# Attention and relation edge passes of a two-layer graph network: chunk loops written out, attention rows weighed tile by tile on two engines

## Chip, cores and metric

The kernel runs on one NeuronCore of a Trainium2 chip. The metric is the device time of one execution in microseconds. The runs of the kernel before took 3088.58 us in the median of 3 (3087.09 to 3091.87).

## What is computed

A block of four layers over 3125 nodes with 256 features and 53125 edges, each added to a residual stream: graph attention, a mixture of experts, a relational graph network of two layers, and a second mixture of experts. The change touches the graph attention and the relational network. Cut to what matters:

```
# graph attention, 4 heads of 64 channels, on the layernormed x
h   = (x @ W.T).reshape(N, H, C)
a_s = einsum('nhc,hc->nh', h, att_src);  a_d = einsum('nhc,hc->nh', h, att_dst)
e   = leaky_relu(a_s[src] + a_d[dst], 0.2)
m   = segment_max(e, dst)                      # src, dst: the edges and one loop per node
p   = exp(e - m[dst])
out = segment_sum((p / (segment_sum(p, dst)[dst] + 1e-16))[:, :, None] * h[src], dst)
out = elu(out.reshape(N, H * C) + bias) + x
# relational network, twice
xt  = einsum('ni,rio->rno', x, W)              # 8 relations
x'  = segment_sum(relu(xt[edge_type, src] + b), dst)
```

## The kernel before

The edges are sorted by target and cut into tiles of 128. An edge pass handles SURE = 26 chunks of CK = 16 tiles. There are three such passes: `gat_pass` for the attention, and `edge_pass` for layers 0 and 1 of the relational network. In each, POOL gathers one row per edge from a table in HBM by one indirect DMA per tile (L715, L1073) into a ring of RING = 48 tiles, three chunks (SLOTS = 3). A gather into a used slot waits for the products that read it (`s_mm`).

In `gat_pass` a gathered row holds 256 features of `h` and 8 columns from D = 256 on, of which the score operations make the weights. For each tile the rows are multiplied by their 4 head weights (`weigh`, L931, four tiles in one VectorE operation), then TensorE multiplies them by the one-hot matrix of their targets (`hot`, 32 wide), which gives the sums of the tile's targets (`ga_A`, L842). ScalarE copies the sums of four tiles to SBUF (`ga_part`, L783), TensorE turns them (`ga_B`, L848), and VectorE adds each tile's 32 columns to `g.ACC` at the tile's first target (L961), after a rescale of one column (L948) for targets whose running maximum changed.

The weights of the next chunk are computed in the same walk. VectorE takes 16 steps (k = 0 to 15) in a chunk, written out in `sums`: each has the rescale, possibly a weighing, one piece of the next chunk's scores (`score`: one-hots at step 1, L874; scans at step 2, L879; L885 at step 3; L900 at step 7; L904 at step 8; the exponents at step 12, L916), and the add. The weighing of group k // 4 + 1 stands at steps 0, 4 and 8, that of the next chunk's first group at step 14. ScalarE's part is `copies`: after the copy of group k it takes its share of the next chunk's scores: copies of gathered columns (L745, L746, which wait for the gathers) and of node columns (L753 to L755) in group 0, peaks in group 1, the exponentials (L767, L769) in group 3. TensorE's is `products`, in the same order. The row that L900 makes is spread over the partitions by a product (L821) for L904.

The order of every queue is that of the program text. Waits are on semaphores; `s_w` counts weighings, and TensorE's products wait for it (L837), one count per group. `g.ACC` is zeroed by a VectorE memset of 128 x 9696 (L983) before the chunks. At the head of a chunk VectorE loads the 16 start columns of the tiles into registers (`load_starts`).

`each_chunk` (L627) runs a body for 24 chunks as a hardware loop of 8 iterations with 3 chunks each, and for the last 2 written out. It serves every engine of `gat_pass` and of `edge_pass` 1 except POOL, whose gathers are written out for all chunks. `table_chunks` (L987) does the same for `edge_pass` 0, whose walk also computes the next layer's table from finished nodes: 6 chunks written out, 6 iterations of 3, and 2 written out. In `edge_pass` ScalarE zeroes the sums by activations of 128 x 3232 (L1109), VectorE builds one-hots (L1199), splits columns of the sums into two parts (L1205, L1207) and adds (L1231). Behind SURE each function has a branch for unsorted edges, which isn't taken here.

## Time and profile before

| | |
|---|---|
| median of the runs | 3088.58 us (3087.09 to 3091.87) |
| profiled execution | 3088.74 us |
| its span in the trace | 3087.0 us |
| busy: PE, DVE, ACT, POOL | 1698.0, 1540.6, 815.6, 1435.4 us |
| mean granted TensorE clock | 0.683 |
| attention pass, first gather to last add | 98.4 to 700.0 us |
| relation pass 0, gathers | 1326.9 to 1849.3 us |
| relation pass 1, gathers | 1878.8 to 2398.7 us |

Times of the trace are microseconds from the span's start. A row of a timeline gives start, duration, engine, line, operation, what is written and read, the number of instructions, and in brackets how long the engine had stood idle and who ended that. "issue" is idle time in which the engine waited for nothing that the profile shows, register instructions and jumps among it. Engines are PE (TensorE), PEld (its weight loads), DVE (VectorE), ACT (ScalarE), POOL (GpSimd) and SP (the queue of most DMAs).

### The profile page before, as it was taken

The page shows a single profiled execution, that of the slowest core. Times are in us where ns is not written, and L with a number is a line of the kernel's source. Part 1 is how long each engine was busy: PE and PEld are TensorE (multiplying, and loading weights), DVE is VectorE, ACT ScalarE, POOL GpSimd, SP SyncE. Part 2 cuts the span into 40 slices and gives each one's busy share as a digit, 9 for nine tenths or more (in the row PEclk, how much of TensorE's full clock was granted, in tenths as well). Part 3 has the DMA queues.
Part 4 walks back from the last instruction along what each step waited for, and adds up shares of the span by engine and source line. Part 5 has one row for each costly group of instructions (what it writes and reads, how often), then busy time and mean ns, then how long its engine had stood idle before and what let it go on. Part 6 is the DMA issues. An engine that isn't in the chain of part 4 may idle for free. (4 is left out here: it accounts for less than half of the span.)

```text
span 3087.0 us, 39384 instructions
## 1 busy us (share of the span) xinstructions
PE 1698.0 (55%) x9758; PEld 1185.4 (38%) x9758; DVE 1540.6 (50%) x4112; ACT 815.6 (26%) x1881; POOL 1435.4 (46%) x1479
## 2 busy tenths in 40 slices
PE   3456565662469808935656664333333506898970
PEld 2233332331458706813333332010001505888860
DVE  4566666677346476523333332222221615787863
ACT  1111111112146404421111112000000105777750
POOL 0577777750200040067777774777777050000006
PEclk9655555555579958957888786555555557999995
DMA  3343333321244123544455553333333415555544
GB/s 108 99 104 103 102 103 102 103 68 52 81 169 149 38 70 112 195 147 145 149 156 158 159 157 108 105 105 105 104 105 106 144 77 194 182 173 171 194 140 121
DMA packets 246358, 383.12 MB, mean 124 GB/s; under 512 B 48348, under 2 KB 188178, under 8 KB 245897
## 3 DMA queue, kind: packets, MB, share of 16 engines
q0 software_dynamic: 70704, 196.84, 21.7%
q1 hardware_dynamic: 175464, 184.22, 17.8%
q8 instruction: 63, 1.03, 0.1%
q14 instruction: 127, 1.04, 0.1%
HBM read 285.37 MB, written 96.18 MB: 124 GB/s over the span
## 5 line engine op out<-in xcount | busy, mean ns | idle before, releaser
L1073 POOL DMA_INDIRECT ep_ring<-rel_table,relI x832 | 789.5, 949 | 300.7 <-issue 297.1
L1231 DVE TENSOR_TENSOR ACC<-ACC,ep_B 128x64 f32 x832 | 184.7, 222 | 750.6 <-PE ep_B L1178 657.7
L715 POOL DMA_INDIRECT ga_ring<-h_table,srcI x416 | 442.8, 1064 | 220.4 <-issue 220.4
L1168 PE MATMUL ep_A<-ep_ring,ep_hot 128*32 128x256 f32 x1664 | 200.3, 569 | 510.6 <-DMA ep_ring<-rel_table,relI 488.4
L1120 ACT ACTIVATE ep_part<-ep_A 128x256 f32<-128x256 f32 x208 | 79.7, 383 | 886.0 <-PE ep_A L1168 886.0
L1168 PEld LDWEIGHTS ep_A<-ep_ring,ep_hot 128*32 128x32 f32 x1664 | 40.1, 131 | 581.1 <-DMA ep_ring<-rel_table,relI 297.2
L1656 PE MATMUL ex_py<-ex_w_lo,ex_h_hi 128*128 128x256 f32 x720 | 213.3, 296 | 15.9 <-DVE ex_h_lo L1775 15.1
L1656 PE MATMUL ex_ph<-ex_x_lo,ex_w_hi 128*128 128x256 f32 (+1 forms) x592 | 189.7, 320 | 34.0 <-ACT ex_h_hi L1721 14.8
L1657 PE MATMUL ex_py<-ex_w_hi,ex_h_lo 128*128 128x256 f32 x720 | 204.3, 284 | 0.0
L1658 PE MATMUL ex_py<-ex_w_hi,ex_h_hi 128*128 128x256 f32 x720 | 204.0, 283 | 0.0
L1720 ACT ACTIVATE ex_hT<-ex_ph,ex_b1c 128x256 f32<-128x256 f32 (+1 forms) x296 | 154.3, 521 | 170.7 <-PE ex_ph L1658 169.7
L1775 DVE TENSOR_TENSOR ex_h_lo<-ex_hT,ex_h_hi 128x256 fp32r<-128x256 f32 (+1 forms) x296 | 142.2, 481 | 109.6 <-ACT ex_h_hi L1721 109.0
L1657 PE MATMUL ex_ph<-ex_x_hi,ex_w_lo 128*128 128x256 f32 (+1 forms) x592 | 185.3, 313 | 0.0
L1658 PE MATMUL ex_ph<-ex_x_hi,ex_w_hi 128*128 128x256 f32 (+1 forms) x592 | 184.6, 312 | 0.0
L1622 POOL DMA_DIRECT2D slots_out<-Y x19 | 13.8, 725 | 347.5 <-DVE Y L1786 334.2
L1178 PE MATMUL ep_B<-ident,ep_part 128*128 128x128 f32 x416 | 121.6, 389 | 65.9 <-ACT ep_part L1120 65.9
L1721 ACT ACTIVATE ex_h_hi<-ex_ph,ex_b1c 128x256 fp32r<-128x256 f32 (+1 forms) x296 | 153.9, 520 | 0.0
L1656 PEld LDWEIGHTS ex_py<-ex_w_lo,ex_h_hi 128*128 128x128 f32 x720 | 138.3, 192 | 29.5 <-DVE ex_h_lo L1775 27.7
L842 PE MATMUL ga_A<-ga_ring,ga_hot 128*32 128x264 f32 x832 | 116.1, 647 | 53.1 <-DVE ga_ring L931 53.1
L1622 POOL DMA_DIRECT2D slots_out<-Z x18 | 13.0, 723 | 271.5 <-DVE Z L1786 271.5
L1657 PEld LDWEIGHTS ex_py<-ex_w_hi,ex_h_lo 128*128 128x128 f32 x720 | 138.5, 192 | 1.6
L1658 PEld LDWEIGHTS ex_py<-ex_w_hi,ex_h_hi 128*128 128x128 f32 x720 | 138.3, 192 | 0.0
(347 smaller groups left out, 4011.2 us busy)
## 6 DMA issues: line engine op xcount, KB each, us to landing
Y<-in_L_ffn_W SPq DMA_DIRECT2D x30, 1024.0 KB
Z<-in_L_ffn_W SPq DMA_DIRECT2D x30, 1024.0 KB
rel_table<-rg_rows SPq DMA_DIRECT2D x25, 1024.0 KB
rel_table<-Z SPq DMA_DIRECT2D x25, 1024.0 KB
ep_ring<-rel_table,relI POOLq DMA_INDIRECT x832, 2.8
slots_in<-zrow SPq DMA_DIRECT2D x6, 2048.0 KB, 13.3
Y<-in_L_ffn_w SPq DMA_DIRECT2D x8, 1024.0 KB
Z<-in_L_ffn_w SPq DMA_DIRECT2D x8, 1024.0 KB
```

The lines of the kernel that those rows point to most:

```text
L715: pool.indirect_dma_start(ring[:, k, :], None, g.Htab, bass.IndirectOffsetOnAxis(g.srcI[:, tile:tile + 1], axis=0)).then_inc(s_g[k // CK], 16)
L842: ins = nc.tensor.matmul(ps_A[k % 2][j * WIN:(j + 1) * WIN, 0:HROW], hot[:, s, t, :], ring[:, s * CK + t, :], start=True, stop=True)
L1073: pool.indirect_dma_start(ring[:, k, :], None, table, bass.IndirectOffsetOnAxis(g.relI[:, tile:tile + 1], axis=0)).then_inc(s_g[k // 4], 16)
L1168: ins = nc.tensor.matmul(ps_A[k % 2][j * WIN:(j + 1) * WIN, 0:D], hot[:, s, 4 * k + j, :], ring[:, s * CK + 4 * k + j, :], start=True, sto ...
L1178: ins = nc.tensor.transpose(ps_B[k % 2][:, j * P:(j + 1) * P], part[:, k % 2, j * P:(j + 1) * P], g.ident[:])
L1231: dve.tensor_tensor(acc, acc, b[:, :, j * WIN:(j + 1) * WIN], ALU.add).then_inc(s_acc, 1)
L1656: nc.tensor.matmul(out, left[0], right[1], start=first, stop=False)
L1657: nc.tensor.matmul(out, left[1], right[0], start=False, stop=False)
L1658: return nc.tensor.matmul(out, left[0], right[0], start=False, stop=last)
L1720: nc.scalar.activation(hT[:, c % 2, :], ps_h[c % 2][:, 0:B], func, bias=bias).then_inc(s_act, 1)
L1721: nc.scalar.activation(h_hi[:, c, :], ps_h[c % 2][:, 0:B], func, bias=bias).then_inc(s_hh, 1)
L1775: dve.tensor_tensor(h_lo[:, c, :], hT[:, c % 2, :], h_hi[:, c, :], ALU.subtract).then_inc(s_hl, 1)
```

## The change

In all three passes the hardware loops over chunks are gone: `each_chunk` and `table_chunks` write out all 26 chunks. The branches for unsorted edges stay.

In `gat_pass`, `weigh` on VectorE takes one tile (128 x 256) instead of four. VectorE weighs tiles 0, 1 and 2 of each group, ScalarE weighs tile 3 with four activations of 128 x 64, one per head, whose scale is the head's weight column. VectorE's tiles stand at step 4q before the score piece (tile 0), after the add of step 4q (tile 2) and at step 4q + 1 before the score piece (tile 1); those of the next chunk's first group at step 13, after its add, and at step 14. ScalarE weighs the fourth tile of group k + 1 right behind the copy of group k, and that of the next chunk's first group behind the exponentials, with a wait on `s_p`. TensorE waits for three counts of `s_w` per group and one of the new `s_wa`. ScalarE zeroes the sums with three activations of 128 x 3232 at its start (`s_zero`), on which VectorE waits in place of its memset.

```diff
--- before.py
+++ after.py
@@ -629,10 +629,7 @@
 
     unsorted = eng.value_load(g.unsorted[0:1, 0:1], min_val=0, max_val=E)
     begin(0, 0)
-    with eng.Fori(0, (SURE - 1) // SLOTS) as i:
-        for s in range(SLOTS):
-            body(i * SLOTS + s, s, i, True)
-    for c in range((SURE - 1) // SLOTS * SLOTS, SURE):
+    for c in range(SURE):
         body(c, c % SLOTS, c // SLOTS, c < SURE - 1)
     with eng.If(unsorted > 0):
         begin(SURE, SURE % SLOTS)
@@ -687,7 +684,7 @@
         ps_L = ctx.enter_context(nc.psum_tensor("ga_L", [P, 512], F32))
         s_g = [g.sem(f"ga_gathered{k}") for k in range(SLOTS)]
         s_ld = [g.sem(f"ga_loaded{k}") for k in range(SLOTS)]
-        s_turn = g.sem("ga_turn"); s_set = g.sem("ga_set"); s_built = g.sem("ga_built")
+        s_turn = g.sem("ga_turn"); s_set = g.sem("ga_set"); s_built = g.sem("ga_built"); s_zero = g.sem("ga_zero")
         s_as = g.sem("ga_asrc"); s_hot = g.sem("ga_hot"); s_T = g.sem("ga_hot_turned"); s_hT = g.sem("ga_hotT")
         s_blk = g.sem("ga_blocks"); s_E = g.sem("ga_nodes"); s_nd = g.sem("ga_node_copied")
         s_R = g.sem("ga_rows"); s_sc = g.sem("ga_scanned"); s_M = g.sem("ga_peaks_turned"); s_pk = g.sem("ga_peaks")
@@ -695,7 +692,7 @@
         s_ze = g.sem("ga_exponents"); s_p = g.sem("ga_weights"); s_r = g.sem("ga_row"); s_S = g.sem("ga_row_spread")
         s_sl = g.sem("ga_fall"); s_pick = g.sem("ga_pick"); s_scl = g.sem("ga_scale")
         s_ch = g.sem("ga_chain")
-        s_w = g.sem("ga_weighed"); s_mm = g.sem("ga_products"); s_cp = g.sem("ga_parts"); s_tp = g.sem("ga_turned")
+        s_w = g.sem("ga_weighed"); s_wa = g.sem("ga_weighed_fourth"); s_mm = g.sem("ga_products"); s_cp = g.sem("ga_parts"); s_tp = g.sem("ga_turned")
         s_rs = g.sem("ga_rescaled"); s_acc = g.sem("ga_added")
         block = ctx.enter_context(nc.Block())
         heads = lambda ap: ap.rearrange("a t h -> a h t")
@@ -738,6 +735,8 @@
 
         @block.scalar
         def _(act):
+            for j in range(KA):
+                nc.scalar.activation(g.ACC[:, j, :].rearrange("p (a c) -> p a c", c=AW // 16), bcast(g.zrow[:, 0:AW // 16], 1, 16), ACT.Copy).then_inc(s_zero, 1)
             act.wait_ge(s_built, 1)
 
             def rows_in(c, s, i):
@@ -768,11 +767,21 @@
                 act.wait_ge(s_S, c + 1)
                 nc.scalar.activation(fall[:].rearrange("p t h -> p (t h)"), ps_L[:, 2 * RW:3 * RW], ACT.Exp).then_inc(s_sl, 1)
 
+            def weigh(c, s, k):
+
+                tile = ring[:, s * CK + 4 * k + 3, :]
+                for h in range(HEADS):
+                    part_h = tile[:, h * CH:(h + 1) * CH]
+                    ins = nc.scalar.activation(part_h, part_h, ACT.Copy, scale=tile[:, D + h:D + h + 1])
+                ins.then_inc(s_wa, 1)
+
             def begin(c, s):
                 rows_in(c, s, c // SLOTS)
                 nodes_in(c)
                 peaks_in(c)
                 weights(c, s)
+                act.wait_ge(s_p, c + 1)
+                weigh(c, s, 0)
 
             def copies(c, s, i, more):
                 n = (s + 1) % SLOTS
@@ -781,6 +790,8 @@
                     act.wait_ge(s_mm, c * G4 + (k + 1))
                     act.wait_ge(s_tp, c * G4 + (k + 1))
                     nc.scalar.activation(part[:, k % 2, 0:HROW], ps_A[k % 2][:, 0:HROW], ACT.Copy).then_inc(s_cp, 1)
+                    if k < G4 - 1:
+                        weigh(c, s, k + 1)
                     if more:
                         if k == 0:
                             rows_in(c + 1, n, i if n else i + 1)
@@ -789,6 +800,8 @@
                             peaks_in(c + 1)
                         elif k == 3:
                             weights(c + 1, n)
+                            act.wait_ge(s_p, c + 2)
+                            weigh(c + 1, n, 0)
 
             each_chunk(act, g, begin, copies)
 
@@ -834,7 +847,8 @@
             def products(c, s, i, more):
                 n = (s + 1) % SLOTS
                 for k in range(G4):
-                    pe.wait_ge(s_w, c * G4 + (k + 1))
+                    pe.wait_ge(s_w, c * (3 * G4) + (3 * k + 3))
+                    pe.wait_ge(s_wa, c * G4 + (k + 1))
 
                     pe.wait_ge(s_cp, c * G4 + (k + 1))
                     for j in range(4):
@@ -922,18 +936,19 @@
                     dve.wait_ge(s_pick, c + 1)
                     dve.tensor_reduce(scale[:, s], pick[:], AX.X, ALU.add).then_inc(s_scl, 1)
 
-            def weigh(c, s, k):
+            def weigh(c, s, k, j):
 
                 if k == 0:
                     dve.wait_ge(s_p, c + 1)
-                tiles = ring[:, s * CK + 4 * k:s * CK + 4 * k + 4, :]
-                rows = tiles[:, :, 0:D].rearrange("p t (a c) -> p t a c", a=HEADS)
-                dve.tensor_tensor(rows, rows, bcast(tiles[:, :, D:D + HEADS], 3, CH), ALU.mult).then_inc(s_w, 1)
+                tile = ring[:, s * CK + 4 * k + j, :]
+                rows = tile[:, 0:D].rearrange("p (a c) -> p a c", a=HEADS)
+                dve.tensor_tensor(rows, rows, bcast(tile[:, D:D + HEADS], 2, CH), ALU.mult).then_inc(s_w, 1)
 
             def begin(c, s):
                 for k in range(CK):
                     score(k, c, s, c // SLOTS)
-                weigh(c, s, 0)
+                for j in range(3):
+                    weigh(c, s, 0, j)
 
             def sums(c, s, i, more):
                 n = (s + 1) % SLOTS
@@ -946,10 +961,12 @@
                         dve.wait_ge(s_acc, c * CK + (k + 8))
                         col = g.ACC[:, :, bass.ds(start, 1)]
                         dve.tensor_tensor(col, col, scale[:, s, :, k:k + 1], ALU.mult).then_inc(s_rs, 1)
-                        if k % 4 == 0 and k < CK - 4:
-                            weigh(c, s, k // 4 + 1)
+                        if k % 4 < 2 and k < CK - 4:
+                            weigh(c, s, k // 4 + 1, k % 4)
+                        elif k == CK - 3 and more:
+                            weigh(c + 1, n, 0, 0)
                         elif k == CK - 2 and more:
-                            weigh(c + 1, n, 0)
+                            weigh(c + 1, n, 0, 1)
                         if more:
                             score(k, c + 1, n, i if n else i + 1)
                         if k % 4 == 0:
@@ -959,6 +976,10 @@
                         j = k % 4
                         b = ps_B[k // 4 % 2][:, 0:KA * P].rearrange("p (a c) -> p a c", a=KA)
                         dve.tensor_tensor(acc, acc, b[:, :, j * WIN:(j + 1) * WIN], ALU.add).then_inc(s_acc, 1)
+                        if k % 4 == 0 and k < CK - 4:
+                            weigh(c, s, k // 4 + 1, 2)
+                        elif k == CK - 3 and more:
+                            weigh(c + 1, n, 0, 2)
 
             first = Steps(dve, s_set)
             first(dve.tensor_reduce(own[:], g.ident[:].rearrange("p (j w) -> p j w", j=4), AX.X, ALU.max))
@@ -980,7 +1001,7 @@
             dve.sem_inc(s_q, 1)
             dve.sem_inc(s_cp, 2)
             dve.sem_inc(s_built, 2)
-            first(dve.memset(g.ACC[:], 0.0))
+            dve.wait_ge(s_zero, KA)
             each_chunk(dve, g, begin, sums)
 
 
@@ -989,13 +1010,8 @@
 
     unsorted = eng.value_load(g.unsorted[0:1, 0:1], min_val=0, max_val=E)
     begin(0, 0)
-    for c in range(2 * SLOTS):
-        body(c, c % SLOTS, c // SLOTS, True, c - LAG if c >= LAG else None, c > LAG)
-    with eng.Fori(0, (SURE - 1) // SLOTS - 2) as i:
-        for s in range(SLOTS):
-            body(i * SLOTS + (2 * SLOTS + s), s, i + 2, True, i * SLOTS + (2 * SLOTS + s - LAG), True)
-    for c in range((SURE - 1) // SLOTS * SLOTS, SURE):
-        body(c, c % SLOTS, c // SLOTS, c < SURE - 1, c - LAG, True)
+    for c in range(SURE):
+        body(c, c % SLOTS, c // SLOTS, c < SURE - 1, c - LAG if c >= LAG else None, c > LAG)
     last()
     with eng.If(unsorted > 0):
         begin(SURE, SURE % SLOTS)
```

## Rows read from the trace of the kernel before

**Rows 1.** Page, costliest groups: line, engine, operation, count, busy us, mean ns, idle before.

```profile
L1073 POOL DMA_INDIRECT ep_ring<-rel_table,relI x832 | 789.5, 949 | 300.7 <-issue 297.1
L715 POOL DMA_INDIRECT ga_ring<-h_table,srcI x416 | 442.8, 1064 | 220.4 <-issue 220.4
```

**Rows 2.** One line's instructions, L715: duration min/median/max in ns.

```profile
L715 POOL DMA_INDIRECT ga_ring<-h_table,srcI x416: 942/946/1997, 98.4 to 666.6; - x139
```

**Rows 3.** Busy time in three chunks' time: stretch, length, then PE, PEld, DVE, ACT, POOL.

```profile
404.33:470.51 66.18, 38.75 (x192) 20.62 (x192) 45.09 (x166) 12.10 (x45) 51.56 (x48) 0.50 0.40 102
```

**Rows 4.** Timelines at the start of the attention stage: DVE, POOL, ACT.

```profile
107.20 8.14 DVE L983 MEMSET ACC<- 128x9696 f32 x1 [2.57 <-issue]
...
109.33 0.94 POOL L715 DMA_INDIRECT ga_ring<-h_table,srcI  x1 [0.30 <-issue]
...
120.94 0.26 ACT L745 ACTIVATE ga_asrc<-ga_ring 128x64 f32<-128x64 f32 x1 [30.43 <-DMA ga_ring<-h_table,srcI]
```

**Rows 5.** Timeline of one chunk of the attention stage, all engines.

```profile
403.74 0.17 DVE L948 TENSOR_TENSOR ACC<-ACC,ga_scale 128x3 f32 x1 [4.39 <-issue]
403.82 1.22 DVE L931 TENSOR_TENSOR ga_ring<-ga_ring 128x1024 f32<-128x1024 f32 x1
404.33 1.53 POOL L715 DMA_INDIRECT ga_ring<-h_table,srcI  x1 [0.30 <-issue]
404.65 0.26 ACT L745 ACTIVATE ga_asrc<-ga_ring 128x64 f32<-128x64 f32 x1 [4.83 <-DMA ga_ring<-h_table,srcI]
404.95 0.25 DVE L961 TENSOR_TENSOR ACC<-ACC,ga_B 128x96 f32 x1
...
405.47 0.69 DVE L874 TENSOR_TENSOR ga_hot<-dstrel,iota 128x512 f32<-128x512 f32 x1
...
410.03 0.22 ACT L753 ACTIVATE ga_both<-ga_E 128x64 f32<-128x64 f32 x1 [2.07 <-PE ga_E L809]
410.15 0.22 ACT L754 ACTIVATE ga_ad<-ga_E 128x64 f32<-128x64 f32 x1
...
411.24 1.99 POOL L715 DMA_INDIRECT ga_ring<-h_table,srcI  x1 [0.30 <-issue]
...
412.64 0.25 DVE L961 TENSOR_TENSOR ACC<-ACC,ga_B 128x96 f32 x1
...
415.13 0.27 DVE L900 TENSOR_TENSOR ga_old<-ga_run,fresh 1x64 f32<-1x64 f32 x1
...
415.73 0.69 PE L821 MATMUL ga_L<-ga_old,ones 1*128 1x64 f32 x2
...
416.85 0.28 DVE L904 TENSOR_TENSOR ga_most<-ga_L,ga_inner 128x128 f32<-128x128 f32 x1
...
419.65 0.29 DVE L916 TENSOR_TENSOR ga_ze<-ga_z,ga_most 128x128 f32<-128x128 f32 x1
...
419.99 0.24 DVE L961 TENSOR_TENSOR ACC<-ACC,ga_B 128x96 f32 x1
...
423.15 0.24 DVE L961 TENSOR_TENSOR ACC<-ACC,ga_B 128x96 f32 x1
```

**Rows 6.** Timeline of DVE: first rescales of other chunks.

```profile
159.53 0.17 DVE L948 TENSOR_TENSOR ACC<-ACC,ga_scale 128x3 f32 x1 [1.28 <-issue]
...
469.98 0.17 DVE L948 TENSOR_TENSOR ACC<-ACC,ga_scale 128x3 f32 x1 [4.44 <-issue]
...
687.01 0.17 DVE L948 TENSOR_TENSOR ACC<-ACC,ga_scale 128x3 f32 x1 [1.12 <-issue]
```

**Rows 7.** Timeline near the end of the attention stage, all engines.

```profile
695.38 1.11 PE L842 MATMUL ga_A<-ga_ring,ga_hot 128*32 128x264 f32 x8 [0.83 <-DVE ga_ring L931]
...
697.93 0.26 DVE L961 TENSOR_TENSOR ACC<-ACC,ga_B 128x96 f32 x1 [0.39 <-PE ga_B L848]
```

**Rows 8.** One line's instructions, L1109 and L1207: duration min/median/max in ns.

```profile
L1109 ACT ACTIVATE ACC<-zrow x4: 2880/2888/2896, 1325.6 to 1880.2; 128x3232 f32<-128x3232 f32 x4
...
L1207 DVE TENSOR_TENSOR ep_x_lo<-ACC,ep_x_hi x25: 424/425/427, 1394.9 to 1858.0; 128x256 fp32r<-128x256 f32 x25
```

## The prediction, made before the change was run

> **What bounds the kernel now.** I began with the page's costliest groups [rows 1]. Three stages gather one table row per edge with indirect DMAs that POOL issues: 416 in the attention stage (L715) and 832 in the two relation passes (L1073). A gather costs POOL 0.946 us when nothing disturbs it [rows 2], and the next starts 0.30 us after it ends, so 1.25 us each. The 832 of the relation passes average 0.949 [rows 1], so nothing disturbs them: 416 x 1.25 = 520 us a pass, the length of each pass's gathers. POOL paces those passes; VectorE, TensorE and ScalarE wait for it there, and the loop overhead of their engines is covered.
>
> The attention stage is different. Its 416 gathers average 1.064 us [rows 1] against a median of 0.946 [rows 2]: 416 x (1.064 - 0.946) = 49 us of extra POOL time, 1.9 us in each of the 26 chunks of 16 gathers. The chunk's timeline shows where it comes from [rows 5]: the gather at 404.33 takes 1.53 us while VectorE's weighing (L931, 128x1024, 1.22 us) runs from 403.82 to 405.04; the one at 411.24 takes 1.99 while the weighing of 411.19 runs to 412.41. Both gathers end 0.81 us after the weighing ends. So a gather that is some 0.14 us old when a weighing is under way stands still until its end. The 8.14 us memset of ACC does no such thing: the gather inside it takes 0.94 [rows 4].
>
> The other loop in this stage is VectorE's own walk through a chunk, from one chunk's first rescale (L948) to the next. One starts at 403.74 and the third after it at 469.98 [rows 5, 6]: 66.24 us for three, 22.1 each; over the whole stage (687.01 - 159.53) / 24 = 21.98 us. In front of a chunk VectorE stands 1.28 us (16 register loads and the loop's bookkeeping), but 4.39 and 4.44 us where the three-chunk loop jumps back [rows 5, 6], and 1.12 in the chunks that are already written out [rows 6]. In one window of 66.18 us POOL issues 48 gathers and is busy 51.56 us, against 48 x 0.946 = 45.4 [rows 3]: it never waits for a free slot, it only suffers the delays. VectorE runs on what POOL delivers, but closely: the chunk of 403.74 lasts until 423.15 + 0.24 = 423.39, 19.65 us, and its next gather had landed (ScalarE's L745 at 404.65) before VectorE needed it [rows 5]. So two loops of nearly equal length are coupled, POOL at 16 x 1.25 + 1.9 = 21.9 and VectorE at 19.65 + (1.28 + 1.28 + 4.4) / 3 = 22.0. A change has to shorten both.
>
> **The change, part by part.**
>
> *Loops written out.* In the attention stage the jump back goes: two gaps of 1.28 and one of 4.4 become three of 1.12 [rows 6], from 2.32 to 1.12 us per chunk, 1.2 us off VectorE's loop. Not seen in the trace is a gap deep in a long straight stretch. Its bounds are 1.12 (the last chunks) and 4.4 (a fetch at a jump); I take 1.12, as the same kind of code shows it twice. In the relation passes POOL's stream is straight before and after; the saved gaps lie under its gathers, so 0, with 3 us either way for gathers that meet VectorE's operations in another phase. If that cover went, the gaps there would count for nothing still, as VectorE only gets fewer of them.
>
> The Trainium skill (Runtime: NRT & Kernel Launch, Instruction fetch mechanics) says that instructions are fetched ahead in sequence and that a taken branch outside the window stalls on a fetch. The gaps of 4.4 against 1.12 agree. By a rule that long straight code is fetched without a stall the gap is 1.12 everywhere, which is the value taken above from the rows.
>
> *Weighing tile by tile.* A 128x256 operation with two inputs in SBUF takes 0.425 us (L1207) [rows 8]; it advances VectorE by about 0.34, since operations overlap by 0.08 (L931 of 1.22 us is followed 1.13 later by the next) [rows 5]. Four weighings of 1.13 = 4.5 us per chunk become twelve tiles. Three places hide part of a tile: behind an add (L961) the next rescale waits 0.38 anyway, so a tile adds 0.16; between rescale and add, 0.22; elsewhere 0.28 to 0.34. With 3 x (0.34 + 0.16 + 0.28) + 0.22 + 0.13 + 0.34 it is 3.0 us, 1.5 us less work.
>
> That saving turns into waits. The chunk of 403.74, step by step (a step is one tile's rescale, score operation and add) [rows 5]: the one-hots (L874) end at 406.16 and can end 0.37 earlier. From there to the add of step 4 (412.64) the path is TensorE and ScalarE: transposes, node products and their copies, then a group's products, copy and transposes; the weighing of 411.19 was hidden in it. The add of step 4 comes 0.45 earlier, no more. From it to L904 (416.85) the weighing was 1.13 of 4.21 us; three tiles cost some 0.7, but L904 also needs the row spread by TensorE: 0.60 us from L900 (415.13) to the product (415.73), and the product takes 0.69. L900 comes 0.07 earlier, so L904 starts at 415.06 + 1.29 = 416.35 or just behind, some 0.47 earlier. From L904 to L916 (2.80 us) the tiles of steps 8 and 9 add 0.47: L916 is where it was. The add of step 12 now waits for products that start after the tile of step 9: tile end to add is 0.06 + 2.55 us (a waiting add at 697.93 for the product of 695.38) [rows 7], so it comes 0.4 late. From there to the end, 3.4 us, one weighing of 1.13 becomes three tiles for 0.7: 0.4 early. Sum: 19.65 us again. VectorE's loop is then 19.65 + 1.12 = 20.8 us. Its bounds are 19.65 - 1.5 + 1.12 = 19.3, if no new wait appears, and 21.3, if each wait I left out costs 0.1 to 0.2.
>
> *POOL's delays.* With a sampling point every 1.25 us, an operation of length L delays a gather with chance L / 1.25 by L / 2 in the mean. For four weighings that gives 4 x 0.98 x 0.61 = 2.4 us per chunk, where the trace has 1.9. For twelve tiles it gives 12 x 0.34 x 0.21 = 0.85; I keep it unscaled. POOL's loop: 20.0 + 0.85 = 20.9 us. Bounds: 20.0 (no delay; the phase is fixed within a chunk, so it can miss all) and 20.0 + 1.9, what the trace has now.
>
> The Trainium skill (SBUF — State Buffer, Who interferes with whom) has a rule against this: an operation with two SBUF inputs takes only the read interface, and descriptor generation is inferred to need the write interface, so it isn't stalled. The trace disagrees: 1.53 and 1.99 us against 0.946. By the rule this part would bring nothing (a rival, below).
>
> *The fourth tile on ScalarE.* Four 128x64 operations; such a one takes 0.22 us and the next follows 0.12 after it (410.03, 410.15) [rows 5], about 0.6 us per group with the last one's end. ScalarE is busy 12 of 66 us [rows 3]. It is queued behind the copy of a group's sums, in front of the next chunk's row copies (L745), where ScalarE stood idle 4.83 us for the gather [rows 5]: hidden. At the chunk's end it stands behind the fall (L769), and is done about when VectorE's third tile is. Cost 0; upper bound 0.3 us per chunk.
>
> *Zeroing.* VectorE's memset of 8.14 us at 107.20 becomes three operations on ScalarE of the size that takes 2.89 us in L1109 [rows 8], 8.7 us in all, done before the 115.3 at which the memset ends now. VectorE then waits for the first gathers, which land at 120.94 in either case [rows 4]. Worth 0.
>
> **The sum.** The loops of 20.8 and 20.9 meet through the gather's landing; coupled loops run a little slower than the slower one, and I add 0.2: 21.1 us. (21.98 - 21.1) x 24 = 21.1 us saved. In the last chunk, which has no scoring, three groups now run tile end, product, copy, transposes, add (2.6 us) with less VectorE work to cover it: 0.3 each, 0.9 lost. Net 20. The profiled execution took 3088.74 us (span 3087.0 and 1.7 around it), 0.16 above the median of 3088.58: 3088.7 - 20 = 3069.
>
> **The rivals.**
> 1. *Less delay or a shorter walk.* The tiles fall between POOL's sampling points, or the waits stay away. Period down to 20.5: (21.98 - 20.5) x 24 - 0.9 = 35 us, 3054. For it: the phase is steady. Against: the loops cap each other.
> 2. *The walk grows* by gaps of 1.9 to 2.4 us or by tiles that wait for their turn: period 21.7 to 22.2, 3083 to 3095, near no change.
> 3. *POOL is delayed by something else*, as the skill's rule would have it: the 49 us stay, period 21.9 to 22.0, 3088 to 3090. Against it: both long gathers end 0.81 us behind a weighing.
> 4. *Slower: fetching.* Straight code of four engines stalls VectorE at each chunk as the jump does now: 19.65 + 4.4 = 24.0 us, +50, 3139. It decides from a mean gap of 2.3 us. Against: 1.12 in the last two chunks.
> 5. *Slower: phase.* Twelve tiles offer twelve chances; if every one catches a gather for 0.3 us, POOL needs 23.6 us a chunk: 3128. It turns to a loss from 2.0 us of delay per chunk. Against: only some 17 sampling points exist in a chunk, and tiles come in bursts of 1.6 us.
>
> **How the numbers follow.** Chances: forecast 0.60 (own range 3061 to 3078), rival 1 0.16, rival 2 0.09, rival 3 0.05, rival 4 0.05, rival 5 0.05. A measurement of this kernel tells 0.2%, 6 us, from no change. Faster: forecast, rival 1 and a little of 2, 0.78. Same: 0.12. Slower: 0.10. The range leaves out rivals 4 and 5, part of 2 and 3 and the far end of 1: 3055 to 3085.
>
> **What the new profile would show.** Right: L715's mean near 1.00 us; gaps of 1.1 us before every chunk's first L948; a chunk every 21.1 us, about 19.7 long with new waits before steps 4, 8 and 12; ScalarE's tiles without a waiter; the relation passes still at 1.25 us a gather. Wrong: a mean gather over 1.06 us (rivals 3, 5), gaps over 1.5 us (2, 4), VectorE's tiles well over 0.45 us, TensorE's products of a group waiting for ScalarE's tile, or a shift outside the attention stage.

## The result, and the profile after

The changed kernel takes 3049.89 us in the median of 4 runs (3047.16 to 3053.90), against 3088.26 for the kernel before on the same chips: a ratio of 0.9875 (0.9858 to 0.9892), 38 us faster. I had forecast 3069 in a range of 3055 to 3085, so the direction was right, the gain nearly twice what I said, and the time below the range. The profiled execution took 3047.59 us with a span of 3045.8.

The costliest gathers on the page of the kernel after (line, engine, operation, count, busy us, mean ns, idle before), which answer to [rows 1]:

```profile
L1089 POOL DMA_INDIRECT ep_ring<-rel_table,relI x832 | 789.5, 949 | 301.8 <-issue 298.8
...
L712 POOL DMA_INDIRECT ga_ring<-h_table,srcI x416 | 406.7, 978 | 220.9 <-issue 220.9
```

The relation passes' gathers are untouched (949 ns before and after). Those of the attention stage fell from 1064 to 978 ns. The instructions of that line (min/median/max), with what its engine and its readers waited for, as in [rows 2]:

```profile
L712 POOL DMA_INDIRECT ga_ring<-h_table,srcI x416: 942/946/1773, 98.9 to 631.0; - x139
its engine sat idle before it (us, times) until:
  issue: 220.9, 416
who waited for it (us, times):
  ACT ga_asrc L744: 78.5, 26
```

Busy time over the stage, first gather to last add (length, then PE, PEld, DVE, ACT, POOL; as [rows 3]):

```profile
98.88:665.45 566.57, 339.64 (x1664) 176.92 (x1664) 363.69 (x1650) 212.24 (x810) 406.67 (x416) 0.50 0.40 104
```

The stage took 98.4 to 700.0 before, 601.6 us, and takes 566.6 now: 35.0 less. The end of the attention stage lies 34.5 us earlier, and the last gather of relation pass 1 34.3 us earlier (2363.5 against 2397.8), so the relation passes add nothing. The rest of the two profiled spans' difference of 41.2 us lies behind them, in the second mixture of experts, which the change doesn't touch; as the kernel after's own four runs differ by up to 7 us, I read nothing into it. The stage's own length is the sharper measure, and I give it for each experiment.

One chunk of the kernel after, all engines, from its first rescale (L963, L948 before) to the next one's; it answers to [rows 5]:

```profile
302.93 0.17 DVE L963 TENSOR_TENSOR ACC<-ACC,ga_scale 128x3 f32 x1 [1.12 <-issue]
...
303.92 0.42 DVE L945 TENSOR_TENSOR ga_ring<-ga_ring 128x256 f32<-128x256 f32 x1
303.96 1.20 POOL L712 DMA_INDIRECT ga_ring<-h_table,srcI  x1 [0.30 <-issue]
...
305.49 0.26 ACT L744 ACTIVATE ga_asrc<-ga_ring 128x64 f32<-128x64 f32 x1 [2.26 <-DMA ga_ring<-h_table,srcI]
...
306.36 0.41 DVE L893 TENSOR_TENSOR_SCAN ga_fw<-ga_cut,ga_R 64x128 f32<-64x128 f32 x1 [0.70 <-PE ga_R L816]
...
310.17 1.05 ACT L775 ACTIVATE ga_ring<-ga_ring 128x64 f32<-128x64 f32 x4
...
311.27 0.25 DVE L978 TENSOR_TENSOR ACC<-ACC,ga_B 128x96 f32 x1 [0.68 <-PE ga_B L862]
...
315.50 0.29 DVE L918 TENSOR_TENSOR ga_most<-ga_L,ga_inner 128x128 f32<-128x128 f32 x1 [0.94 <-PE ga_L L834]
...
319.31 0.26 DVE L978 TENSOR_TENSOR ACC<-ACC,ga_B 128x96 f32 x1 [0.30 <-PE ga_B L862]
...
323.39 0.17 DVE L963 TENSOR_TENSOR ACC<-ACC,ga_scale 128x3 f32 x1 [1.11 <-issue]
```

The reader is to see four things. The period is 323.39 - 302.93 = 20.46 us, and most chunks have it; the mean is 20.52. The gap ahead of a chunk is 1.12 us every time; there is no 4.4 any more. The new waits stand where I put them: 0.68 before the add of step 4, 0.94 before L918 (L904 before) at step 8, 0.30 before the add of step 12. And the gather of 303.96, which a tile of 303.92 to 304.34 catches, ends at 305.16, 0.82 us after the tile: the same mechanism as before, with 0.25 lost instead of 0.58 and 1.04 [rows 5].

The groups of the stage (busy us, mean ns, idle before and its releasers):

```profile
L945 DVE TENSOR_TENSOR ga_ring<-ga_ring 128x256 f32<-128x256 f32 x312 | 130.1, 421 | 0.3 <-issue 0.2
...
L775 ACT ACTIVATE ga_ring<-ga_ring 128x64 f32<-128x64 f32 x416 | 109.3, 336 | 0.0
L978 DVE TENSOR_TENSOR ACC<-ACC,ga_B 128x96 f32 x416 | 101.8, 245 | 28.5 <-PE ga_B L862 28.2
```

ScalarE's tile (L775) costs 1.05 us for its four operations of 336 ns, not the 0.6 I estimated. No group's idle time names L775 as its releaser, so it is hidden all the same. The zeroing (L739) starts at 97.49 us, takes 8.5 us and is worth nothing, as the first gathers land later.

Five figures carry the rest, counted from each kernel's timeline over chunks 1 to 24 (the first is chunk 0): the mean period, first rescale to the next chunk's; the mean gap ahead of a chunk; the walk (first rescale to end of last add, median) and in it the wait before the scan (L893 after, L879 before, median), which is 0.65 to 0.76 when the gather has landed early enough and more when VectorE waits for POOL; and POOL's delays in the stage, what its 416 gathers take above 0.946 us each. The stage is first gather to last add. All in us.

| kernel | period | gap | walk | scan's wait | POOL's delays | stage |
|---|---|---|---|---|---|---|
| before | 21.98 | 2.17 | 19.65 | 0.76 | 49.9 | 601.6 |
| after | 20.52 | 1.12 | 19.36 | 0.71 | 13.5 | 566.6 |
| loops_out | 20.99 | 1.12 | 19.80 | 1.88 | 25.4 | 576.8 |
| tiles_in_loops | 21.96 | 2.12 | 19.85 | 0.75 | 12.5 | 601.5 |
| relation_out | 21.97 | 2.17 | 19.64 | 0.76 | 49.4 | 601.3 |
| four_on_vector | 22.66 | 1.12 | 21.49 | 0.65 | 19.0 | 621.2 |
| three_in_one | 20.76 | 1.12 | 19.56 | 2.17 | 19.4 | 569.7 |
| no_weighing | 20.12 | 1.12 | 18.99 | 3.13 | 4.3 | 551.4 |
| after_pause | 20.66 | 0.63 | 20.03 | 1.04 | 16.2 | 570.2 |
| loops_pause | 20.98 | 0.64 | 20.28 | 1.88 | 25.2 | 577.3 |
| early_hot | 20.66 | 1.12 | 19.38 | 1.03 | 16.1 | 569.8 |
| two_each | 20.47 | 1.13 | 19.34 | 2.23 | 12.2 | 563.7 |

A median hides one thing in the kernel before: its chunks come in threes, and in the third of each, the one ahead of the jump back, the scan waits 1.70 to 1.78 us. One such row (the kernel before):

```profile
384.11 0.41 DVE L879 TENSOR_TENSOR_SCAN ga_fw<-ga_cut,ga_R 64x128 f32<-64x128 f32 x1 [1.70 <-PE ga_R L803]
```

So once in three chunks VectorE stood about 1.0 us longer for POOL's gather, and POOL, which never waited for a slot, set the pace of the kernel before by a little. The prediction read the chunk of 403.74 [rows 5], one of those that don't wait.

### The profile page after: what moved, and what is told of

The parts are those of the page before. It is cut to its first block and busy times, and to the rows that moved or that the text cites. A ratio compares the mean times of both kernels' runs of the same rounds, so it can differ in the third digit from the quotient of the medians.

```text
span 3045.8 us, 36918 instructions
## 1 busy us (share of the span) xinstructions
PE 1694.8 (56%) x9758; PEld 1179.7 (39%) x9758; DVE 1497.3 (49%) x4319; ACT 923.2 (30%) x2300; POOL 1399.1 (46%) x1479
## 5 line engine op out<-in xcount | busy, mean ns | idle before, releaser
L712 POOL DMA_INDIRECT ga_ring<-h_table,srcI x416 | 406.7, 978 | 220.9 <-issue 220.9
L1672 PE MATMUL ex_py<-ex_w_lo,ex_h_hi 128*128 128x256 f32 x720 | 213.5, 297 | 16.1 <-DVE ex_h_lo L1791 15.3
```

The lines of the kernel that those rows point to most:

```text
L712: pool.indirect_dma_start(ring[:, k, :], None, g.Htab, bass.IndirectOffsetOnAxis(g.srcI[:, tile:tile + 1], axis=0)).then_inc(s_g[k // CK], 16)
L1672: nc.tensor.matmul(out, left[0], right[1], start=first, stop=False)
```

## The experiments

**Each half alone.** The kernel before with the loops of all three passes written out, and nothing else:

```diff
-    with eng.Fori(0, (SURE - 1) // SLOTS) as i:
-        for s in range(SLOTS):
-            body(i * SLOTS + s, s, i, True)
-    for c in range((SURE - 1) // SLOTS * SLOTS, SURE):
+    for c in range(SURE):
         body(c, c % SLOTS, c // SLOTS, c < SURE - 1)
...
```

> The kernel before with the chunk loops of all three edge passes written out, weighing and zeroing as before. Theory A (POOL leads the attention stage of the kernel before, slowed by the 128x1024 weighings it meets; VectorE's gaps at the loop's jump are slack): the gaps in front of a chunk fall to 1.12 us, VectorE then waits for the gathers instead, the period stays at 21.9 us give or take 0.5 (the phase can be luckier or unluckier) and the time at 3076 to 3100. Rival B (VectorE's own walk leads): the period falls by the 1.2 us of gaps to 20.7 and the time by 29 us to 3059.

Measured: 3057.54 us (3055.18 to 3061.52), ratio 0.9907 (0.9890 to 0.9923); the stage takes 576.8 us. Three gathers, the weighings that meet them and the scan (rows of loops_out's timeline; L928 is the weighing, L876 the scan):

```profile
307.36 1.28 DVE L928 TENSOR_TENSOR ga_ring<-ga_ring 128x1024 f32<-128x1024 f32 x1
307.38 0.95 POOL L712 DMA_INDIRECT ga_ring<-h_table,srcI  x1 [0.30 <-issue]
...
312.28 0.41 DVE L876 TENSOR_TENSOR_SCAN ga_fw<-ga_cut,ga_R 64x128 f32<-64x128 f32 x1 [1.92 <-PE ga_R L800]
...
315.58 1.22 DVE L928 TENSOR_TENSOR ga_ring<-ga_ring 128x1024 f32<-128x1024 f32 x1
316.13 1.49 POOL L712 DMA_INDIRECT ga_ring<-h_table,srcI  x1 [0.30 <-issue]
```

The time is that of rival B (3059), but its reason, a period that VectorE sets at 20.7, isn't: the period is 20.99. The loops alone give 25 of the stage's 35 us. Two things follow. POOL leads: the scan waits 1.92 us, 1.2 above its least, since the gather lands late, and POOL's loop, 20.0 + 25.4 / 26 = 20.98, is the period. And POOL's delays halved (49.9 to 25.4 us) with the very same weighings, as these now fall elsewhere between the gathers: that of 307.36 touches nothing. The 24.5 us that POOL lost less are nearly all of the 24.8 us that the stage gained. Why the two loops settle in this phase, and not in one with the old delays and no gain, no run shows.

One chunk of this kernel had its gathers early by accident. VectorE's rows at both ends of it, and at the scan:

```profile
349.70 0.17 DVE L945 TENSOR_TENSOR ACC<-ACC,ga_scale 128x3 f32 x1 [1.12 <-issue]
...
353.55 0.41 DVE L876 TENSOR_TENSOR_SCAN ga_fw<-ga_cut,ga_R 64x128 f32<-64x128 f32 x1 [0.76 <-PE ga_R L800]
...
369.94 0.17 DVE L945 TENSOR_TENSOR ACC<-ACC,ga_scale 128x3 f32 x1 [1.11 <-issue]
```

It is VectorE's own loop in straight code with the old weighing: 369.94 - 349.70 = 20.24 us, of which 1.12 is gap and 19.1 the walk, where in the loops of the kernel before the same walk with the same wait of 0.76 takes 19.5 to 19.65. So writing the loops out also took 0.4 to 0.5 us from inside the walk.

Next the other half, the kernel after with the loops put back:

```diff
-    for c in range(SURE):
+    with eng.Fori(0, (SURE - 1) // SLOTS) as i:
+        for s in range(SLOTS):
+            body(i * SLOTS + s, s, i, True)
+    for c in range((SURE - 1) // SLOTS * SLOTS, SURE):
         body(c, c % SLOTS, c // SLOTS, c < SURE - 1)
...
```

> The changed kernel with the three chunk loops put back. Theory A (the gathers' delays were the cost): POOL's extra time per chunk falls from 1.9 to about 0.5 us, but VectorE's walk of 19.35 us plus gaps of 1.28, 1.28 and 4.4 us is 21.7 us a chunk and now leads: about 7 us below the kernel before, 3082. Rival B (the tiles alone bring the gain, loops or not): 3055. If both parts are needed together, this run and the one with the loops alone written out are both far from 38 us.

Measured: 3088.09 us (10 runs, 3084.53 to 3092.06), ratio 1.0006 (0.9997 to 1.0016). Nothing is gained, though POOL's delays fall from 49 us to 12.5 as in the kernel after. Where they went, its gathers' line shows:

```profile
L715 POOL DMA_INDIRECT ga_ring<-h_table,srcI x416: 940/946/1771, 99.9 to 647.2; - x139
...
  issue: 214.8, 392
  PE ga_A L859: 23.6, 24
```

The 3082 of theory A was 6 us too low. POOL now waits 23.6 us for free slots, in 24 places, which it never did in the kernel before; it runs ahead, and the stage is as long as it was. So here VectorE's walk sets the pace (19.85 us and gaps of 1.27, 1.27 and 4.0 to 4.4). In the kernel before POOL led, but by little: by an estimate from its rows, VectorE's extra wait of 1.0 us in every third chunk is all that it could gain there, 0.3 us a chunk or 8 us in the stage. The rest of the 49.9 us of delays was slack, as VectorE's own looped chunk was nearly as long. Here even those 8 us are missing, which fits the looped walk: with tiles it is 19.85 us, with the weighing 19.5 to 19.65.

This kernel also shows the price inside the walk by itself. First rescale and last add of a chunk in the loop, and of chunk 24, which is written out:

```profile
625.60 0.17 DVE L966 TENSOR_TENSOR ACC<-ACC,ga_scale 128x3 f32 x1 [1.27 <-issue]
...
645.21 0.25 DVE L981 TENSOR_TENSOR ACC<-ACC,ga_B 128x96 f32 x1
...
667.67 0.17 DVE L966 TENSOR_TENSOR ACC<-ACC,ga_scale 128x3 f32 x1 [1.13 <-issue]
...
686.73 0.24 DVE L981 TENSOR_TENSOR ACC<-ACC,ga_B 128x96 f32 x1
```

The walks are 19.86 and 19.30 us, with the same instructions and the same wait of 0.76 at the scan. Row by row the looped one falls back in small amounts: it is 0.12 us late after the first add, 0.28 at the add of step 4 and 0.65 at that of step 7, wins back 0.2 where L921 waits for TensorE, and ends 0.56 late.

**The relation passes.** The kernel before with only their loops written out (a second `each_chunk_out`, and `table_chunks` as in the change):

```diff
-                each_chunk(eng, g, begin, lambda c, s, i, more: body(c, s, i, more, None, False))
+                each_chunk_out(eng, g, begin, lambda c, s, i, more: body(c, s, i, more, None, False))
```

> The kernel before with the loops of the two relation passes alone written out. POOL paces both passes at 1.25 us a gather, so every theory of the attention stage says no change: 3088, within 4 us. If the 38 us lie partly in the relation passes, it is faster by over 5.

Measured: 3087.30 us (10 runs, 3083.49 to 3092.41), ratio 0.9994 (0.9985 to 1.0004). Nothing, as expected: POOL paces these passes in either form.

**Split or help?** The kernel after with the fourth tile on VectorE too, behind the add of step 4q + 1 (step 14 for the next chunk's first group), and none on ScalarE:

```diff
-                        if k % 4 == 0 and k < CK - 4:
-                            weigh(c, s, k // 4 + 1, 2)
+                        if k % 4 < 2 and k < CK - 4:
+                            weigh(c, s, k // 4 + 1, 2 + k % 4)
...
+                        elif k == CK - 2 and more:
+                            weigh(c + 1, n, 0, 3)
```

> The changed kernel with the fourth tile of each four on VectorE too, behind the add of step 4q + 1 (and of step 14). Theory A (VectorE's walk of 20.47 us leads in the changed kernel): four more operations of 0.42 us, 0.16 us each where a rescale waits anyway, and products that start up to 0.5 us later in each group: 0.6 to 1.5 us more per chunk, 3065 to 3085. Rival B (POOL leads with its delays): four more meetings of 0.07 us in the mean, 0.3 us per chunk, 3057.

Measured: 3103.32 us (3100.69 to 3103.57), ratio 1.0051 (1.0034 to 1.0068): 53 us above the kernel after. Its adds, and what they wait for:

```profile
L971 DVE TENSOR_TENSOR ACC<-ACC,ga_B x416: 215/246/257, 134.1 to 719.3; 128x96 f32 x139
...
  PE ga_B L855: 56.4, 79
```

Neither theory had it (A said 3065 to 3085): the period is 2.1 us longer, where A's sum gave 0.6 to 1.5. Sixteen tiles make the walk 21.5 us. The adds wait twice as long for a group's products as in the kernel after (56.4 us against 28.2), as a group's last tile comes a step later, and POOL, which waits 29.9 us for slots here, runs ahead. Splitting without ScalarE's help is a loss.

The reverse, ScalarE's fourth tile kept and VectorE's three in one operation where the weighing stood before:

```diff
-                tile = ring[:, s * CK + 4 * k + j, :]
-                rows = tile[:, 0:D].rearrange("p (a c) -> p a c", a=HEADS)
-                dve.tensor_tensor(rows, rows, bcast(tile[:, D:D + HEADS], 2, CH), ALU.mult).then_inc(s_w, 1)
+                tiles = ring[:, s * CK + 4 * k:s * CK + 4 * k + 3, :]
+                rows = tiles[:, :, 0:D].rearrange("p t (a c) -> p t a c", a=HEADS)
+                dve.tensor_tensor(rows, rows, bcast(tiles[:, :, D:D + HEADS], 3, CH), ALU.mult).then_inc(s_w, 1)
```

> The changed kernel with VectorE's three tiles of a group in one operation of 128x768 (about 0.96 us) where the kernel before had its four; the fourth stays on ScalarE. Theory A (splitting matters by the delays of POOL, the fourth on ScalarE by the length of VectorE's walk): POOL leads with 0.6 to 0.9 us of delays per chunk, 20.7 us a chunk, 3050 + 0.25 x 24 = 3056, near the kernel with the loops alone written out. Rival B (the gain beyond the loops is all ScalarE's help): 3050 or less.

Measured: 3051.54 us (3051.18 to 3051.74), ratio 0.9882 (0.9866 to 0.9899). Its groups:

```profile
L712 POOL DMA_INDIRECT ga_ring<-h_table,srcI x416 | 412.3, 991 | 221.5 <-issue 221.5
...
L945 DVE TENSOR_TENSOR ga_ring<-ga_ring 128x768 f32<-128x768 f32 x104 | 100.3, 965 | 0.2 <-issue 0.2
```

That lies between the two forecasts (3056 and 3050), and the four runs lie within the range of the kernel after's, so the stage has to tell them apart: it is 569.7 us, 3.1 longer. Of the 10.2 us between loops_out and the kernel after, this simpler form has 7.1; in the medians, 6.0 of 7.6. The operation is 965 ns in place of 1232, and POOL, which leads here (the scan waits 2.17 us), loses 19.4 us instead of 25.4; that the shorter operation is the reason is argued and not shown, as the phase moves too. Splitting brings POOL's loss down to 13.5, but lengthens the walk with its least wait until VectorE's loop is as slow as POOL's.

**Does POOL's stream set the floor?** loops_out without the weighing (the attention rows stay unweighed: that part of the computation is missing):

```diff
-                dve.tensor_tensor(rows, rows, bcast(tiles[:, :, D:D + HEADS], 3, CH), ALU.mult).then_inc(s_w, 1)
+                dve.sem_inc(s_w, 1)
```

> The kernel with the loops alone written out, and without the weighing: the attention rows are summed unweighed, so this part of the computation is missing. Theory A (the delays of the gathers come from operations with two SBUF inputs, the weighings above all): POOL's extra time falls from 0.9 to about 0.1 us per chunk, POOL leads at 16 x 1.25 = 20.0 to 20.1 us, and the time is 3057.5 - 0.8 x 25 = 3037. Rival B (the delays have another source): POOL's extra time stays at 0.9, 3057.

Measured: 3036.22 us (3032.34 to 3039.13), ratio 0.9825 (0.9808 to 0.9841). The two groups that tell who leads:

```profile
L712 POOL DMA_INDIRECT ga_ring<-h_table,srcI x416 | 397.0, 954 | 224.5 <-issue 224.5
...
L876 DVE TENSOR_TENSOR_SCAN ga_fw<-ga_cut,ga_R 64x128 f32<-64x128 f32 x26 | 10.7, 412 | 86.2 <-PE ga_R L800 86.2
```

The gathers lose 4.3 us in all and the scan waits 86.2 us for them: a period of 20.12, POOL's 16 x 1.25 = 20.0 and its few delays. That is what is left when the weighing is free, as theory A had it; the kernel after is 14 us above.

**Which loop leads in the kernel after?** A memset of 128x512 on VectorE ahead of each chunk's last add, once in the kernel after and once in loops_out:

```diff
+                        if k == CK - 1:
+                            dve.memset(spare[:], 0.0)
```

> The changed kernel with one more VectorE operation per chunk, a memset of 128x512 in front of the last add (about 0.48 us long, some 0.40 more in the walk; it reads nothing, and the long memset of ACC delayed no gather). Theory A (in the changed kernel VectorE's walk leads and POOL's 0.47 us of delays per chunk are only what keeps it in step): the period grows by all of it, 20.47 to 20.87 us, POOL's extra time per chunk grows or POOL runs ahead, and the time is 10 us above the changed kernel, 3060. Rival B (POOL leads): nothing changes, 3050.

> The kernel with the loops alone written out, with the same extra memset per chunk. Theory A (there POOL leads with 0.9 us of delays by the 128x1024 weighings, and VectorE waits 1.1 us more than it must for the gathers' transposes): the memset is taken from that wait, period 20.9 as before, 3057.5. Rival B (the walk leads there too): 3067.

after_pause: 3054.78 us (3053.71 to 3059.78), ratio 0.9888 (0.9871 to 0.9904), 4.9 above the kernel after (the kernel before took 3090.99 beside it, 2.7 more than beside the kernel after) and between the two forecasts. loops_pause: 3066.91 us (3056.04 to 3070.04), ratio 0.9927 (0.9910 to 0.9943). The premise, that VectorE's loop gets longer by the memset, failed. Ends of a chunk in after_pause's groups:

```profile
L964 DVE TENSOR_TENSOR ACC<-ACC,ga_scale 128x3 f32 x416 | 68.7, 165 | 54.5 <-DVE ACC L981 16.7 <-issue 0.4
L976 DVE MEMSET ga_spare<- 128x512 f32 x26 | 12.6, 485 | 1.4
```

The gap ahead of a chunk shrank from 1.12 to 0.63 us by about what the memset takes: the next chunk's register loads seem to run on while VectorE works, and the memset is absorbed. What remains is 3.6 us in the stage, with POOL's delays up from 13.5 to 16.2 us and gathers that land later for the scan; a shift between the two loops would do that, but it isn't shown to be the cause. loops_pause has the stage of loops_out in its profiled execution (577.3 us, a run of 3056.04), with the memset taken from the gap there too. Its three other runs were some 10 us longer and put the median at rival B's 3067; no trace explains them, and in the profiled one POOL leads, against rival B: inconclusive.

The other way round, I shortened VectorE's path to the scan by building the one-hots ahead of the weighing in step 0:

```diff
-                if k == 1:
+                if k == 0:
...
+                        if k == 0 and more:
+                            score(k, c + 1, n, i if n else i + 1)
...
```

> The changed kernel with the one-hots of the next chunk (the operation on which TensorE's transposes and so VectorE's waits at steps 2 to 4 hang) in step 0 ahead of its weighing instead of step 1. Theory A (the walk leads): the chain from the one-hots to the add of step 4 starts some 0.8 us earlier, the walk gets shorter by up to that, POOL leads from about 20.1 us on: 3050 - 0.37 x 24 = 3041. Rival B (POOL leads already): 3050.

Measured: 3053.34 us (3049.71 to 3054.74), ratio 0.9877 (0.9860 to 0.9893): no gain. The scan then waits 1.03 us for the gather, POOL's delays rise to 16.1 us, and the period is 20.66. POOL's loop, 20.0 + 13.5 / 26 = 20.5, and VectorE's, 19.36 + 1.12 = 20.5, are of one length in the kernel after. VectorE's hardly contains a wait for POOL: the written-out chunk of tiles_in_loops, whose gathers POOL had issued some 20 us earlier, has 19.30 + 1.13 = 20.43. Shorten one loop, and the other takes over.

**What in an operation delays a gather?** Two variants of loops_out with another operation in the weighing's place, at the same shape: a `tensor_scalar` by 1.0 in place (rows unweighed), and a memset (rows zeroed). Neither computes the attention.

```diff
-                dve.tensor_tensor(rows, rows, bcast(tiles[:, :, D:D + HEADS], 3, CH), ALU.mult).then_inc(s_w, 1)
+                dve.tensor_scalar(rows, rows, 1.0, None, ALU.mult).then_inc(s_w, 1)
```

> The kernel with the loops alone written out, its weighing replaced by a multiplication with 1.0 in place: one SBUF input, same tiles, 128x1024. The weighing is missing from the computation. If only operations that read two SBUF inputs delay a gather, POOL's extra time is 0.15 us per chunk as without the weighing. If a VectorE operation with one SBUF input and output delays it too, it is 0.4 us or more.

> The same with a memset of the same rows: no input. The attention rows are zeroed, so this part of the computation is missing. Theory A (the input side is what collides): POOL's extra time is 0.15 us per chunk, however long the memset takes (0.9 to 1.1 us). If any long VectorE operation that writes SBUF delays a gather: 0.7 to 0.9 us.

scalar_for_weighing took 3054.43 us in its one run; POOL's delays are 24.2 us and the stage 573.4. Its timeline, POOL and VectorE (L871 builds the one-hots from two inputs):

```profile
315.94 1.28 POOL L712 DMA_INDIRECT ga_ring<-h_table,srcI  x1 [0.31 <-issue]
...
316.42 0.69 DVE L928 TENSOR_SCALAR ga_ring<-ga_ring 128x1024 f32<-128x1024 f32 x1
...
321.84 0.90 DVE L928 TENSOR_SCALAR ga_ring<-ga_ring 128x1024 f32<-128x1024 f32 x1
322.53 1.03 POOL L712 DMA_INDIRECT ga_ring<-h_table,srcI  x1 [0.30 <-issue]
...
325.09 0.75 DVE L928 TENSOR_SCALAR ga_ring<-ga_ring 128x1024 f32<-128x1024 f32 x1
325.11 0.95 POOL L712 DMA_INDIRECT ga_ring<-h_table,srcI  x1 [0.30 <-issue]
...
326.21 0.68 DVE L871 TENSOR_TENSOR ga_hot<-dstrel,iota 128x512 f32<-128x512 f32 x1
326.37 1.35 POOL L712 DMA_INDIRECT ga_ring<-h_table,srcI  x1 [0.30 <-issue]
```

One input is enough, which is the second of the two cases written down (0.4 us or more a chunk; it is 0.93): the gather of 322.53 ends at 323.56, 0.82 us after the operation that it met. One that begins 0.02 us ahead of a gather does nothing (325.09), as the weighing in loops_out. The gather of 315.94 shows something no weighing did: an operation that begins 0.48 us behind it costs it 0.33. In 19 meetings of this kind the operation begins 0.29 to 0.61 us behind the gather, and the gather ends 0.11 to 0.12 us after it; why, no run shows. And 0.40 of this chunk's 0.93 us of delays come from the one-hots, which now stand where a gather begins. So an operation of 0.75 us in place of 1.22 saves POOL next to nothing (24.2 against 25.4 us): others of the walk take its place as the one that is met.

memset_for_weighing took 3088.47 us in its one run, with 39.7 us of delays, more than the weighing causes, and a stage of 590.6. Its timeline, POOL and VectorE:

```profile
349.47 0.91 DVE L928 MEMSET ga_ring<- 128x1024 f32 x1 [0.16 <-issue]
350.05 1.36 POOL L712 DMA_INDIRECT ga_ring<-h_table,srcI  x1 [0.30 <-issue]
350.30 0.29 DVE L917 TENSOR_TENSOR ga_pick<-ga_fall,ga_sel 128x192 f32<-128x192 f32 x1
...
352.92 0.91 DVE L928 MEMSET ga_ring<- 128x1024 f32 x1 [0.16 <-DVE ACC L945]
352.96 0.95 POOL L712 DMA_INDIRECT ga_ring<-h_table,srcI  x1 [0.30 <-issue]
353.74 0.20 DVE L958 TENSOR_TENSOR ACC<-ACC,ga_B 128x96 f32 x1
```

What was written ahead of this run fits neither way. The gather of 352.96 lies wholly within a memset and takes 0.95; the one of 350.05 ends at 351.41, 0.82 us after L917 (350.30 to 350.59), which reads two operands of SBUF and stood queued right behind the memset. POOL loses 1.5 us a chunk where 0.15 or 0.9 was expected. A memset alone holds nothing, but a two-input operation behind it does, as if from the memset's time on. L958, whose second input is PSUM, doesn't.

The Trainium skill (SBUF — State Buffer, Who interferes with whom) says that VectorE operations with at most one SBUF input outside the two-port modes don't contend with GpSimd, that `tensor_scalar` can enter such a mode, and that whoever issues first keeps the shared pair. The memset's 0.95, the one-input operation's 1.03 and the untouched gathers of 307.38 and 325.11 agree with that; the gather of 315.94, delayed by an operation that began after it, doesn't. Its inference that two SBUF inputs leave descriptor generation alone, on which rival 3 rests, doesn't hold here: the gathers of [rows 5] and the one of 350.05 show the contrary. They fit another line of the same section, that an operation with two SBUF inputs contends with a GpSimd instruction that reads SBUF, as the gather reads its indices (`srcI`) there.

**A candidate.** early_hot with two of a group's four tiles on ScalarE for groups 1 to 3, nine tiles a chunk left to VectorE:

```diff
-                    if k < G4 - 1:
-                        weigh(c, s, k + 1)
+                    if k == 0:
+                        weigh(c, s, 1, 2)
+                        weigh(c, s, 1)
+                        weigh(c, s, 2, 2)
...
```

> A candidate: the changed kernel with the one-hots in step 0, and in groups 1 to 3 of a chunk tiles 2 and 3 on ScalarE (where it stood idle for the gathers) and tiles 0 and 1 on VectorE, in step 4q before the add and behind it. Nine VectorE tiles per chunk in place of twelve. Theory A (POOL at 20.0 plus its delays and VectorE's walk are within 0.1 us of each other, so both must fall): delays 0.3 to 0.45 us, walk 0.3 us shorter, period 20.3, 3050 - 4 = 3046. Rival B (ScalarE becomes late, its seven tiles of 1.05 us delay the peaks or the copies): 3055 or more.

Measured: 3047.10 us (3044.94 to 3049.85, 4 runs), ratio 0.9866 (0.9849 to 0.9882), near the 3046 of theory A, though the period of 20.47 is above its 20.3. The walk has 1.5 us of slack at the scan (2.23 against 0.71), and POOL leads, with 12.2 us of delays, hardly fewer than in the kernel after. The stage is 2.9 us shorter; the interval overlaps that of the kernel after, so it is level or a little better, not a clear win.

## Why the prediction was wrong

I forecast a period of 21.1 us and it is 20.52: 0.58 x 24 = 13.9 us, with 0.6 in the last chunk, is nearly the 15 by which the stage's gain (35.0) exceeds my 20. The other 3 of the medians' 38 lie outside the stage. By its steps:

- *Two coupled loops of nearly equal length, both to be shortened*: right for the kernel before (POOL at 21.9 with VectorE waiting in one chunk of three), and tiles_in_loops bears it out: POOL's delays fall to 0.5 a chunk with no gain. What was wrong is that I took the delays, 1.9 us a chunk, as a property of the weighing. loops_out halves them without touching it, so they depend on the phase between the loops. Had they stayed at 1.9 there, POOL's loop of 21.9 us would have left that kernel no gain; that they fell is luck as far as the forecast goes.
- *Loops written out, 1.2 us a chunk*: the gaps were right (1.12 in every chunk, no stall in straight code; as the mean before was 2.17, the gaps gave 1.05). **This step failed** by leaving out a term: inside the walk, the loops cost another 0.5 us (19.85 against 19.3 to 19.35 with tiles, 19.5 to 19.65 against 19.1 without). VectorE's loop came to 20.48 and not 20.8. I had looked for the loop's price only where the engine visibly stood at the head of a chunk. The relation passes, 0: right.
- *Tiles, "that saving turns into waits", walk 19.65 again*: the mechanism was right to the step, three new waits of 0.68, 0.94 and 0.30 where I placed them, and in loops the walk comes out at 19.85, 0.2 above. The tiles didn't shorten VectorE's loop (20.24 in loops_out's free chunk, 20.47 after); all they bring comes through POOL.
- *POOL's delays, 0.85*: **this term was mis-sized** too, 0.5 was measured (13.5 us in 26 chunks), so POOL's loop is 20.5 and not 20.9. The sum took gathers and tiles as independent, but the phase is fixed within a chunk; only 65 of 416 gathers were delayed by more than 0.02 us. The forecast named the fixed phase as the reason for its lower bound and then took the value for a free one.
- *Coupling, 0.2*: 0.04 at most, the mean of 20.52 above the 20.48 of walk and gap. All three terms were needed for the miss of 0.58: this one is 0.16 of it, and the other 0.4 needed both loops to be shorter, since either at its forecast length would have held the period at 20.8 or more.
- *ScalarE's tile, 0*: right as a cost, though it takes 1.05 us and not 0.6; four_on_vector, 53 us slower, shows what it hides.
- *Zeroing, 0*: right. *Last chunk, 0.9 lost*: 0.3 (13.26 against 12.95 us), as its adds wait 2.3 us but fewer operations lie between.

Rival 1, period 20.5 and 3054 us at a chance of 0.16, is what happened, by both of its reasons, and its 3054 lies 4 us above the median. Its case against, that the loops cap each other, holds in the kernel after too, but at a lower cap. Rivals 2 to 5 fell: no gap over 1.13 us ahead of any chunk, a gather's mean of 978 ns, and 0.5 us of delays a chunk where rival 5 wanted 2.0.

Open: which of the two loops is last in the kernel after (their lengths differ by less than 0.1 us), what sets the phase between them and so POOL's delays, why loops_pause spread, why a looped walk falls back by 0.5 us, and what delays a gather when an operation begins behind it (315.94).

## What to carry to other kernels

Where two engines feed each other in rounds, a delay that one of them suffers costs only as much as the other engine's loop is shorter: look in every chunk of a repeating pattern, and not in one, whether either waits for the other, and by how much above its least, before pricing the delay. Any change of one loop can also move the phase, and the delays with it. A loop's overhead isn't only the gap at its head: compare the same stretch looped and written out where a trace has both. When an operation of one engine disturbs another's stream, moving a quarter of it to an idle third engine brought 7.1 of the 10.2 us to be had here beyond the loops, and cutting the rest fine 3.1.

## What the hardware showed beyond that

- For the weighings and tiles it decides which of the two began first, within some hundredths of a microsecond: a tile that began 0.04 us ahead of a gather cost it 0.25 (303.92, 303.96), a weighing 0.02 ahead nothing (307.36, 307.38); yet of the kernel after's tiles 0.02 ahead, six cost their gather 0.26. The delayed gather ends 0.81 to 0.82 us after the operation, for 128x192, 128x256 and 128x1024 alike.
- A weighing that shares its start with a gather is longer itself: 1.28 us for 1.22 (307.36, 315.58).
- A two-input operation queued behind a memset delays a gather from within the memset (1.36 us for 0.95).
- A copy of 128x64 on ScalarE with a scale column takes 336 ns and the next follows 0.24 later; without it 220 ns and 0.12 [rows 5].
- Register loads seem to run ahead under queued work: a memset of 0.485 us took 0.49 off the gap behind it (0.48 in loops_pause).
